# Two adjacency compares of each later head pair on Pool instead of VectorE

**Trace summary.** One profiled execution on the slowest core, in us unless ns is written; L12 is line 12 of the kernel. 1 busy time (PEld: TensorE's weight loads), 2 busy tenths in 40 slices (PEclk: granted clock), 3 DMA queues, 4 the chain that ended last, 5 costly groups with the idle time before them and its releaser, 6 DMA issues.

```text
span 213.9 us, 6677 instructions; the slowest of 8 cores (209.8 to 213.9 us)
## 1 busy us (share of the span) xinstructions
PE 190.0 (89%) x2919; PEld 162.4 (76%) x2919; DVE 169.3 (79%) x302; ACT 147.0 (69%) x296; POOL 22.2 (10%) x30
## 2 busy tenths in 40 slices
PE   0297999799999998898999989788899999999992
PEld 0297989588888888898979859664357988888850
DVE  1565899849989999999999999859854899990162
ACT  3336446599999999999599999981652797630002
POOL 3000520500000000000000000197420000000000
PEclk9999699999999999999999999999979999999998
DMA  4999813992000002232230001997600475000002
GB/s 90 311 301 335 306 43 120 276 339 108 2 0 3 0 0 45 61 91 64 65 91 3 3 3 26 316 326 297 221 2 3 152 240 199 2 3 0 3 0 98
DMA packets 5389, 24.32 MB, mean 114 GB/s; under 512 B 864, under 2 KB 880, under 8 KB 3184
## 3 DMA queue, kind: packets, MB, share of 16 engines
q1 hardware_dynamic: 5360, 23.89, 35.0%
HBM read 23.35 MB, written 0.54 MB: 112 GB/s over the span
## 4 chain that ended last, share of the span: by engine, by line
PE 68%; DVE 13%; DMA 6%; issue 4%; POOL 3%; ACT 2%; SPq 1%; DVEq 0%; POOLq 0%
PE ps L522 15%; PE ps L374 14%; PE ps L375 13%; PE ps L376 13%; PE ps L526 7%; DMA region_b<-in_xT 6%; POOL ln_r L349 2%; PE ps L504 2%; DVE region_x L869 2%; DVE region_g L879 2%; DVE region_g L856 1%; DVE region_g L913 1%; ACT region_x L677 1%; PE ps L589 1%; PE ps L471 1%
## 5 line engine op out<-in xcount | busy, mean ns | idle before, releaser
L704 ACT ACTIVATE region_g<-region_b,big_s 128x256 fp8e4<-128x256 f32 x192 | 80.9, 504 | 4.2 <-DMA region_b<-s1T_dram 4.2
L522 PEld LDWEIGHTS ps<-region_w,region_g 128*128 128x128 fp8e4 x768 | 36.9, 98 | 6.4 <-issue 6.4
L522 PE MATMUL ps<-region_w,region_g 128*128 128x66 f16 x768 | 37.9, 194 | 3.4 <-issue 3.2
L526 PE MATMUL ps<-region_w,mask_u 128*128 128x66 f16 x384 | 37.1, 193 | 1.5 <-issue 1.5
L374 PE MATMUL ps<-region_b,region_g 128*128 128x256 f16 (+1 forms) x144 | 36.0, 261 | 0.3 <-DVE region_b L1191 0.2
L374 PE MATMUL ps<-region_a,region_x 128*128 128x256 f16 x128 | 34.9, 273 | 1.4 <-DVE region_g L879 0.7
L376 PE MATMUL ps<-region_b,region_g 128*128 128x256 f16 (+1 forms) x144 | 36.0, 261 | 0.0
L375 PE MATMUL ps<-region_b,region_g 128*128 128x256 f16 (+1 forms) x144 | 36.0, 261 | 0.0
L376 PE MATMUL ps<-region_a,region_x 128*128 128x256 f16 x128 | 34.9, 273 | 0.0
L375 PE MATMUL ps<-region_a,region_x 128*128 128x256 f16 x128 | 34.9, 273 | 0.0
L526 PEld LDWEIGHTS ps<-region_w,mask_u 128*128 128x128 fp8e4 x384 | 24.7, 97 | 1.8 <-issue 1.8
(11 more groups left out here) (174 smaller groups left out, 416.1 us busy)
## 6 DMA issues: line engine op xcount, KB each, us to landing
region_s<-in_w SPq DMA_DIRECT2D x8, 1024.0 KB, 7.0
region_b<-in_xT SPq DMA_DIRECT2D x3, 1024.0 KB, 15.1
region_g<-in_adjT SPq DMA_DIRECT2D x2, 1024.0 KB, 17.5
region_b<-s1T_dram SPq DMA_DIRECT2D x2, 1024.0 KB, 8.9
region_g<-in_w_seqT SPq DMA_DIRECT2D x4, 256.0 KB, 6.3
region_b<-in_xT SPq DMA_DIRECT2D x2, 512.0 KB, 8.5
region_g<-in_w_seq SPq DMA_DIRECT2D x1, 1024.0 KB, 19.7
region_x<-in_w_out SPq DMA_DIRECT2D x4, 256.0 KB, 3.8
```

The lines of the kernel that those rows point to most:

```text
L522: pe.matmul(acc[:, hh * 2 * V1:(hh + 1) * 2 * V1], g_f8[:, 2 * q + hh, j, own], w[:, j, hh, part * 2 * V1:(part + 1) * 2 * V1], start=(fir ...
L526: last = pe.matmul(acc.rearrange("p (h k c) -> p h k c", k=2, c=V1)[:, :, 1, :], mask_f8[:, j, own], w[:, j, :, (2 * part + 1) * V1:(2 * p ...
L704: inst = act.activation(g_f8[:, 2 * q + hh, j, :], s1_rows[:, 2 * q + hh, :], ACT.Sigmoid, bias=big_s2[:, j, 2 * q + hh:2 * q + hh + 1], s ...
```

**Old kernel.**

| what | value |
|---|---|
| median of 3 runs | 215.39 us (215.39 to 216.08) |
| the profiled execution's own time | 215.66 us |
| its span on the slowest core (core 6) | 213.9 us |
| spans of the 8 cores | 209.8 to 213.9 us |
| PE busy | 190.0 us (89%) |
| DVE busy | 169.3 us (79%) |
| ACT busy | 147.0 us (69%) |
| POOL busy | 22.2 us (10%) |
| compares on ACT (L704) | 192, 80.9 us |
| compares on DVE (L913) | 64, 17.6 us |

**Task.**

```python
seq = (x @ W_seq).reshape(N, H, DH)          # N = 2048, H = 16, DH = 32
score1 = jnp.einsum('nhd,d->hn', seq, a1)
score2 = jnp.einsum('nhd,d->hn', seq, a2)
scores = score1[:, :, None] + score2[:, None, :]
scores = jax.nn.leaky_relu(scores, negative_slope=ALPHA)
scores = scores + (1.0 - adj)[None, :, :] * MASK_VAL
attn = jax.nn.softmax(scores, axis=-1)
hidden = jnp.einsum('hij,jhd->ihd', attn, seq).reshape(N, D_IN)
hidden = hidden @ W_out + b_out
x = x + jax.nn.elu(hidden)
...
# then layer norms, a dense layer, and 8 experts with 256 rows each:
h = gelu(einsum('metd,edf->metf', g, w1) + b1); y = einsum('metf,efd->metd', h, w2) + b2
out = gelu(y @ next_w + next_b)
```

**Change tried.** Each half of a pair is dealt out to three engines instead of two. In the table `DVE_UNITS` each entry is a pair, its two numbers the compares of VectorE in the two halves; `POOL_UNITS` is the same for Pool. ScalarE has what is left: it makes one compare less in the second half of the seventh pair, one less in the second half of the eighth, and one more in that pair's first half. Pool starts the compares of pair q when VectorE has made the weight products of pair q-1, and the mask of a second half now waits for Pool's compares also.

```diff
-DVE_UNITS = [[8, 16], [8, 8], [4, 4]] + [[2, 2]] * 3 + [[1, 1]] * 2
+DVE_UNITS = [[8, 16], [8, 8], [4, 2], [2, 0], [2, 0], [2, 0], [1, 0], [0, 0]]
+POOL_UNITS = [[0, 0], [0, 0]] + [[0, 2]] * 6
...
     order = [(TB * jb + j, hh) for j in range(TB) for hh in range(2)]
-    n = DVE_UNITS[q][jb]
-    picked = {i * 16 // n for i in range(n)} if n else set()
-    return [u for i, u in enumerate(order) if i in picked], [u for i, u in enumerate(order) if i not in picked]
+    n = DVE_UNITS[q][jb] + POOL_UNITS[q][jb]
+    picked = [i * 16 // n for i in range(n)] if n else []
+    mine = DVE_UNITS[q][jb]
+    return ([order[i] for i in picked[:mine]], [u for i, u in enumerate(order) if i not in picked],
+            [order[i] for i in picked[mine:]])
...
+            def compare(q, jb):
+
+                mine = units(q, jb)[2]
+                for i, (j, hh) in enumerate(mine):
+                    h = 2 * q + hh
+                    inst = pool.tensor_scalar(g_u8[:, h, j, :], s1_rows[:, h, :], neg_s2[:, j, h:h + 1], POS1,
+                                              ALU.is_gt, ALU.mult)
+                    if i == len(mine) - 1:
+                        inst.then_inc(pool_cmp, 1)
+
+            pool.wait_ge(mask_made, JB)
+            pool.wait_ge(thr_done, NCH)
+            pool.wait_ge(square_step, CH * NCH)
+            pool.wait_ge(wseq_lo_done, 2)
+            for i in range(2):
+                pool.wait_ge(s1_rows_in[i], 16)
+            for q in range(2, PAIRS):
+
+                pool.wait_ge(prod_done, 2 * (q + 1))
+                for jb in range(JB):
+                    compare(q, jb)
+
...
                 dve.wait_ge(act_cmp, act_cmp_count(q, jb))
                 dve.wait_ge(dve_cmp, dve_cmp_count(q, jb))
+                if pool_cmp_count(q, jb):
+                    dve.wait_ge(pool_cmp, pool_cmp_count(q, jb))
```

More of the change, by code:

```diff
@@ L223, in gat_moe_kernel @@
         ones_set = sem("ones_set")
-        act_cmp, dve_cmp, g_ready = sem("act_cmp"), sem("dve_cmp"), sem("g_ready")
+        act_cmp, dve_cmp, pool_cmp, g_ready = sem("act_cmp"), sem("dve_cmp"), sem("pool_cmp"), sem("g_ready")
         prod_done, w_hi_done, w_ready = sem("prod_done"), sem("w_hi_done"), sem("w_ready")
@@ L257, in dve_cmp_count, with pool_cmp_count @@
             return sum(1 for h in halves[:JB * q + jb + 1] if units(*h)[0])
+        def pool_cmp_count(q, jb):
+            return sum(1 for h in halves[:JB * q + jb + 1] if units(*h)[2])
         def act_cmp_count(q, jb):
```

**Outcome.** The edit cost 0.66% of the run time.

The changed kernel takes 216.20 us (median of 13 runs, 215.13 to 219.87). The kernel before, run beside it, had a median of 215.39 us, and the ratio of changed to before is 1.0066 with a 95% interval of 1.0037 to 1.0095: slower by 0.66%, about 1.4 us.

A forecast was written before the change was run, and what follows sets the result against it. It took VectorE's weights, then ScalarE's compares before the last mask, to bound the last pairs. Of 2.5 to 3.0 us off VectorE, 0.8 us reached the end, Pool nothing net: 214.6 us, 213.3 to 216.6 in 8 of 10 cases.

The forecast's parts named there:

- Step 1: Last two pairs: TensorE waits for VectorE, 0.88 us before the seventh, 1.32 us before the eighth; ScalarE's compares hold the last mask.
- Step 2: VectorE loses 11 compares, some 0.28 us each: about 2.5 us before the seventh pair's weights, 3.0 us before the eighth's.
- Step 3: Pool's twelve compares, estimated at 0.4 us each, cost little beside VectorE's operations from PSUM: nothing net at the end.
- Step 4: Pool compares block VectorE 0.8 us or more per pair, last mask waits: about 217.0 us; slower by over 0.5%, chance 0.22.

**Why the prediction was wrong.**

The prediction was 214.6 us, a little faster. Measured were 216.20 us and a ratio of 1.0066 (1.0037 to 1.0095), slower. Two things failed: Pool's work was put at nothing net for VectorE, which took the gain away, and the sum had no term for what VectorE's earlier products release, which made a loss of it.

**Main cause.** TensorE stood 0.33 to 1.96 us in the middle of the eighth pair on five of eight cores, behind a packet of its own instructions that came late; in the kernel before no core stood at this place. The change had taken away the two compares on VectorE between the seventh pair's weights, which let TensorE start that pair, and the eighth pair's products, which let 4 MB of expert weights be loaded. As seen from TensorE the loads began 0.3 us sooner. The instruction packet, which before had started at most 0.7 us behind the loads' first packet, now started 2.1 to 3.8 us behind it. Holding only the loads back by some 2.3 us brought the changed kernel to 1.0001 (0.9969 to 1.0034); doing only the earlier loads, in the kernel before and with no work on Pool, gave 1.0050 (1.0007 to 1.0093), with the eighth pair's weights also 0.13 us later; the hold in the kernel before gave 0.9999 (0.9962 to 1.0035). In the traced executions it took 18.7 to 19.4 us from the seventh pair's weights to the last sums of the attention before, and after the change 19.0 to 20.8 us on the five cores with the stand and 18.2 to 18.3 on the three without. On the core with 20.8 us the clock also fell after the stand, and no run separates the two. That the packet waits in the queues of the DMA engines behind the loads' packets is inferred from their order; no run showed a queue. The Trainium skill, page "Runtime: NRT & Kernel Launch", section "Instruction fetch mechanics", says that the sequencer fetches instructions in 16 KiB blocks through its own DMA queue and that this is mostly hidden. The block size agrees with the traces (packets of 16,384 bytes); hidden it was not here: also in the kernel before TensorE stood 0.39 to 1.09 us on all eight cores for the packet behind this one.

**Step 1: what bounds the last two pairs.** The prediction said that TensorE waits for VectorE before the seventh and the eighth pair, and that ScalarE's compares hold the last mask. That was right. In the changed kernel with the loads held back and the fourth pair's two compares back on VectorE, the last mask still started with ScalarE's last compare, 0.7 to 0.8 us behind VectorE's weights on seven of eight cores.

**Step 2: 2.5 and 3.0 us less on VectorE.** The compares taken off are worth about that: nine of them at 0.27 us, 2.4 us, up to the seventh pair's weights. But the time that VectorE took from the end of the first pair's last products up to there grew from 62.95 to 63.55 us.

**Step 3: "nothing net at the end" for Pool. This step failed.** It put a Pool compare at 0.4 us and let it fall beside operations that don't meet it. A compare took 1.14 us undisturbed, 3.37 us in the median and 12.69 us at worst. It cost VectorE in two ways: 1.50 us of standing in the fourth pair, and 1.5 us of meeting each other, which the twelve compares cost also when they were added to the kernel before and nobody waited for them (62.95 to 64.47 us). The account closes: 62.95 - 2.4 + 1.5 + 1.5 = 63.55 us. For a pair's two Pool compares that is 0.5 us on average, as much as the 0.5 us that they save. So the offload gave VectorE nothing and left it 0.27 us later at the eighth pair. The Trainium skill, page "SBUF — State Buffer", section "Who interferes with whom", says that a VectorE instruction with two SBUF inputs contends with a GpSimd instruction that reads SBUF, and that the second to come is blocked. The traces agree: VectorE's products, masks and low parts are all of that kind, and Pool's compare waited beside them. The trace of the kernel before had a hint, a VectorE operation of 2.01 us instead of 1.22 beside Pool work; the prediction read in it what Pool does to VectorE, and not what a VectorE without gaps does to Pool.

**Step 4: the way to the other side.** It was named as VectorE held up by Pool, at 0.8 us or more for each pair of compares and with the last pair's mask waiting too, 217.0 us. The mechanism existed, but at 0.5 us, the one mask that waited was the fourth pair's, and VectorE came out 0.27 us later instead of 1.5 to 2. The slowdown of 1.4 us was the late instructions, as it was gone with the loads held back; the prediction did not have them. It had asked when VectorE's weights end, and not what else VectorE's earlier products release.

**What would have been won.** With the loads held back and the two compares of the fourth pair left on VectorE the kernel took 0.9969 (0.9931 to 1.0007) of the time before: at most a small gain, of the size of the predicted 0.8 us, and not clear of none.

**What to carry to other kernels.**

When work is taken off an engine, list everything that its next instructions release, bulk loads above all: a load that starts 0.3 us sooner can overtake something small and urgent, here a packet of TensorE's own instructions. A stand of TensorE in the middle of a group of matmuls, where no semaphore is waited for, can be a sign of that; look in the DMA view for an instruction packet that landed shortly before TensorE came back (1.3 to 1.5 us here), and compare with the kernel before, which may have such stands at other places. Before giving elementwise work to Pool, price it beside what VectorE does at that time, not by its length in an idle stretch.

**What was not expected of the hardware.**

- TensorE stood up to 1.96 us for one late packet of its instructions, with its data ready. On core 4 of the changed kernel, after that stand, the granted clock also fell from 1.00 to 0.59 in the mean of the next 3.5 us, so it was at 1.2 GHz for most of them. On the four cores that stood 0.33 to 1.68 us it did not fall there. The windows of core 4 (the clock is the third number from the end):

```profile
133.00:135.00 2.00, 1.14 (x37) 1.17 (x38) 2.00 (x3) 1.97 (x5) 0.00 (x0) 1.00 1.06 320
135.00:137.50 2.50, 0.54 (x18) 0.41 (x14) 2.12 (x8) 1.85 (x4) 1.69 (x2) 1.00 0.94 236
137.50:141.00 3.50, 3.50 (x64) 3.38 (x64) 0.83 (x4) 0.46 (x2) 3.33 (x5) 0.59 0.98 316
```

- A compare on Pool takes 1.14 us for 128x256 where the multiplication of the same shape and types takes 0.47 us.
- A Pool operation beside a row of VectorE operations without a gap can take eleven times its own length (12.69 us against 1.14), and not only one operation's length more.
